# Trading two elementwise jobs between VectorE and GpSimd in the first attention layer: scaling the exponentials, and the last addition of the rotary embedding

### What is the reference?

```python
xn = _layernorm(x)                                   # x: (4, 512, 256)
q, k, v = split_heads(xn @ Wq), split_heads(xn @ Wk), split_heads(xn @ Wv)
q, k = _apply_rope(q, cos, sin), _apply_rope(k, cos, sin)
    # rx1 = x1 * cos - x2 * sin ; rx2 = x1 * sin + x2 * cos
scores = einsum('bhqd,bhkd->bhqk', q, k) / sqrt(128)
attn = softmax(where(causal, NEG_INF, scores), axis=-1)
ctx = einsum('bhqk,bhkd->bhqd', attn, v)
x = x + ctx @ Wo + moe(xn)                           # 64 experts, 6 per token, and a shared one
x = x + second_layer(x)                              # degree-4 polynomial attention and a ternary feed-forward
```

### What does the change do?

In each step, the four multiplications of the exponentials by the reciprocal sums go from GpSimd to VectorE, right behind the reciprocal and ahead of the cosine product of k. The two additions that finish the rotary embedding of q and k go from VectorE to GpSimd, right behind the two sine products. The semaphores are the same as before.

```diff
@@ GpSimd, one step
                     for n, (t, table) in enumerate(((qs, rope_q), (ks, rope_k))):
                         pool.wait_ge(swapped, 2 * (2 * g + n + 1))
                         nc.gpsimd.tensor_tensor(t[:], t[:], table[:, 1, :], ALU.mult).then_inc(crossed, 1)
-                if not isinstance(g, int) or 1 <= g <= STEPS:
-                    pool.wait_ge(inv_rdy, g)
-                    settle(pool)
-                    for qb in range(4):
-                        c, n = QBLOCK[qb]
-                        row = pr[(j - 1) % 2][:, c:c + n]
-                        nc.gpsimd.tensor_scalar(row, row, rl[:, qb:qb + 1], 1.0, ALU.mult, ALU.mult).then_inc(norm_rdy, 1)
+                    for n, (t, s) in enumerate(((qr, qs), (kr, ks))):
+                        pool.wait_ge(scaled, 2 * g + n + 1)
+                        pool.wait_ge(crossed, 2 * g + n + 1)
+                        nc.gpsimd.tensor_tensor(t[:], t[:], s[:], ALU.add).then_inc(roped, 1)
@@ VectorE, one step
                     v.reciprocal(rl[:], lsum[:]).then_inc(inv_rdy, 1)
+                    dve.wait_ge(inv_rdy, g)
+                    for qb in range(4):
+                        c, n = QBLOCK[qb]
+                        row = pr[(j - 1) % 2][:, c:c + n]
+                        v.tensor_scalar(row, row, rl[:, qb:qb + 1], None, ALU.mult).then_inc(norm_rdy, 1)
                 if project:
                     dve.wait_ge(proj_ps, 2 * g + 2)
@@
                 if project:
-                    for n, (t, s) in enumerate(((qr, qs), (kr, ks))):
-                        dve.wait_ge(scaled, 2 * g + n + 1)
-                        dve.wait_ge(crossed, 2 * g + n + 1)
-                        v.tensor_tensor(t[:], t[:], s[:], ALU.add).then_inc(roped, 1)
                     if follows_shared(i, j):
```

### What does the profiler show before the change?

One profiled execution on the slowest core, in us unless ns is written; L12 is line 12 of the kernel. 1 busy time (PEld: TensorE's weight loads), 2 busy tenths in 40 slices (PEclk: granted clock), 3 DMA queues, 4 the chain that ended last, 5 costly groups with the idle time before them and its releaser, 6 DMA issues.

```text
span 1568.8 us, 23655 instructions
## 1 busy us (share of the span) xinstructions
PE 1353.2 (86%) x7496; PEld 976.4 (62%) x7496; DVE 1035.6 (66%) x1712; ACT 719.8 (46%) x1596; POOL 777.0 (50%) x892
## 2 busy tenths in 40 slices
PE   4977879999999999999997788866689989989894
PEld 3756557767776777778885565644545656556552
DVE  5569845655565555567775777745487876787675
ACT  2333244535544444454443364632276474574740
POOL 1237635545455444534235877856265463463533
PEclk9888889999999999999999899987889999999997
DMA  6000032212212112100201223534000000000001
GB/s 222 1 1 1 2 93 71 67 46 91 65 44 92 56 54 75 61 11 1 81 1 41 74 55 47 82 41 41 10 1 1 1 1 1 0 0 0 1 1 53
DMA packets 27919, 62.16 MB, mean 40 GB/s; under 512 B 5649, under 2 KB 12434, under 8 KB 27442
## 3 DMA queue, kind: packets, MB, share of 16 engines
q1 hardware_dynamic: 18818, 38.73, 7.5%
q0 software_dynamic: 7712, 20.98, 7.1%
q10 hardware_dynamic: 1296, 1.36, 0.3%
HBM read 52.66 MB, written 8.39 MB: 39 GB/s over the span
## 4 chain that ended last, share of the span: by engine, by line
PE 23%; issue 10%; DVE 9%; POOL 8%; ACT 4%; DMA 1%; POOLq 0%; DVEq 0%; ACTq 0%
PE ps L1613 5%; POOL grow L496 3%; POOL pr L512 2%; PE ps L1511 2%; PE ps L1454 2%; PE ps L1599 2%; PE ps L1564 2%; PE ps L1315 1%; PE ps L1440 1%; PE ps L1317 1%; PE ps L1316 1%; PE ps L1586 1%; DVE acc L990 1%; POOL pack L583 1%; DMA grow<-expert_rows,slot_now 1%
## 5 line engine op out<-in xcount | busy, mean ns | idle before, releaser
L1511 PE MATMUL ps<-pT,vt 128*128 128x512 f32 (+3 forms) x512 | 164.7, 462 | 68.7 <-DVE pT L1048 66.9
L512 POOL TENSOR_SCALAR pr<-pr,rl 128x128 f32<-128x128 f32 (+3 forms) x256 | 218.8, 867 | 0.1
L505 POOL TENSOR_TENSOR qs<-qs,rope_q 128x512 f32<-128x512 f32 x64 | 82.8, 1293 | 257.9 <-ACT qs L693 243.6
L680 ACT ACTIVATE pr<-ps,nmax 128x128 f32<-128x128 f32 (+3 forms) x256 | 132.1, 524 | 142.4 <-DVE nmax L1005 128.7
L1454 PE MATMUL ps<-kr,qr 128*128 128x128 f32 (+3 forms) x512 | 185.4, 486 | 0.0
L1511 PEld LDWEIGHTS ps<-pT,vt 128*128 128x128 f32 x512 | 99.1, 202 | 132.2 <-DVE pT L1048 73.7
L574 POOL TENSOR_SCALAR_AFFINE_SELECT sq<-sq 128x128 f32<-128x128 f32 (+1 forms) x192 | 86.0, 468 | 142.2 <-ACT sq L744 142.2
L713 ACT COPY ctxT<-ps 128x512 f32<-128x512 f32 x64 | 37.4, 585 | 255.5 <-PE ps L1511 255.5
L1613 PE MATMUL ps<-sq,vaug 128*32 128x512 f32 (+3 forms) x512 | 152.1, 440 | 2.5 <-DVE sq L1209 2.5
L1005 DVE TENSOR_REDUCE nmax<-ps 128x1 f32<-128x128 f32 (+3 forms) x256 | 114.9, 486 | 43.8 <-PE ps L1455 39.4
L1440 PE MATMUL ps<-wo,ctxT 128*128 128x256 f32 x512 | 131.6, 402 | 9.3 <-DVE acc L982 8.6
(11 more groups left out here) (221 smaller groups left out, 3337.2 us busy)
## 6 DMA issues: line engine op xcount, KB each, us to landing
wgu<-in_wgu SPq DMA_DIRECT2D x32, 384.0 KB, 3.3
wraw<-in_wqkv SPq DMA_DIRECT2D x9, 768.0 KB, 4.6
wdn<-in_wdn SPq DMA_DIRECT2D x32, 192.0 KB, 3.4
expert_rows<-eo POOLq DMA_DIRECT2D x32, 128.0 KB, 3.0
acc<-in_x SPq DMA_DIRECT2D x4, 512.0 KB, 6.0
xn_rows<-xn SPq DMA_DIRECT2D x4, 512.0 KB, 3.4
wo<-in_wo SPq DMA_DIRECT2D x8, 256.0 KB, 2.6
grow<-expert_rows,slot_now POOLq DMA_INDIRECT x96, 3.8
```

What stands on the lines that cost most here:

```text
L512: nc.gpsimd.tensor_scalar(row, row, rl[:, qb:qb + 1], 1.0, ALU.mult, ALU.mult).then_inc(norm_rdy, 1)
L680: nc.scalar.activation(pr[(j - 1) % 2][:, c:c + n], ps[:, 3 * 512 + c:3 * 512 + c + n], ACT.Exp, bias=nmax[:, qb:qb + 1], accum_out=lsum[: ...
L1511: last = mm(bank(7, kb * P, S), unit_v[:, kb, hh * HD:(hh + 1) * HD], pT[:, c:c + w], start=n == 0, stop=n == 3)
```

### How long did it take before?

| what | value |
|---|---|
| median of 3 runs | 1579.13 us (1577.1 to 1584.43) |
| span of the profiled execution, first to last instruction | 1568.8 us |
| TensorE matmul busy | 1353.2 us (86%) |
| VectorE busy | 1035.6 us (66%) |
| GpSimd busy | 777.0 us (50%) |
| ScalarE busy | 719.8 us (46%) |
| mean granted TensorE clock | 0.943 |
| scaling of the exponentials on GpSimd (L512) | 256 instructions, 218.8 us |

### What was expected?

The combine stage was to decide, through waits on GpSimd's products and gathers, then VectorE's sums. About 8 us from sixteen steps plus half of two 3 to 4 us savings made about 11: 1568 us, range 1556 to 1582.

### Did it help?

The edit cost 7.9% of the run time.

The changed kernel takes 1696.36 us (median of 4 runs, 1692.72 to 1703.27) against 1578.12 us of the kernel before beside it: 1.0792 times as long, 95% interval 1.075 to 1.0833. It is slower by some 118 us. The span of the profiled execution is 1691.1 us (1568.8 before).

What follows compares the result with a forecast made beforehand.

Steps and rivals of the forecast that it cites:

- The swapped jobs end well before TensorE needs them: Experts stage: TensorE is busy 497.8 of 515 us and the moved jobs finish early, so no change was expected there.
- take 1.2 us, at most 1.9: VectorE, each step: time for the four multiplications gained, priced by columns from one 128x512 multiplication of 0.48 us.
- 0 to 0.7 us a step: VectorE, each step: net saving from losing additions of 1.22 and 0.68 us and gaining four multiplications.
- About 1.0 us less: GpSimd, each step: loses 3.50 us of multiplications, gains two 1.26 us additions; sixteen combine steps at 0.5 us give about 8.
- Twice in the combine stage: Scores begin 7.5 us after a late sine product; 3.8 us afterwards, saving 3 to 4 us, twice, half counted.
- The way in which the change was said to lose: GpSimd's additions, stretched by VectorE, delay q and k: 0.3 us in each of 64 steps, 1598 us; slower had chance 0.13.

### Why was the prediction wrong?

**The main cause.** A gain to 1568 us was forecast, and the kernel lost 118 us, to 1696.36. GpSimd holds up the four multiplications that were moved to VectorE. They take 3.8 us in an expert step, where they were priced at 1.2, since three of the four start while GpSimd is at a sine product or at one of the additions that were moved to it, and end only when that instruction ends: the block of 384 columns took 1.44 us beside a running addition and 0.41 us at its shortest. VectorE's cosine product of k and its copy of the gathered expert tokens stand behind them, and TensorE waits for that copy 69.5 us in the 32 expert steps, against 6.3 us before. With the same change made from multiplications that also write out a row sum, which GpSimd does not hold (475 ns for 256 columns, 473 to 478 in the expert steps, beside the same GpSimd work), the kernel took 1603.82 us, 1.9% (1.3 to 2.5) over the kernel before in place of 7.9%. So some 92 of the 118 us went when the holding went. About 8 of these 92 us are not the holding as such but longer turns of the experts' loop, whose cause is not shown (last section). That form also makes the multiplications themselves slower (0.74 us for 512 columns against 0.47); how much of the remaining 1.9% comes from that was not measured.

The Trainium skill's page "SBUF — State Buffer", section "Who interferes with whom", states a rule for this: VectorE in a 2-port mode and GpSimd share a pair of ports, and "Whoever issues first gets the shared pair for the whole instruction"; the trace agrees where the order is plain (the 384 columns, begun 0.11 us after GpSimd's addition, took 1.44 us against 0.41 and ended after it). The same section leaves the form with an accumulator out of the 2-port modes; that agrees too (0.74 us for 512 columns, never held).

Point by point:

- **"The swapped jobs end well before TensorE needs them", so that nothing was expected in the expert stage: wrong, and the step that cost most.** Only the swapped jobs themselves were looked at, not what stands behind them in VectorE's order. The four multiplications went in ahead of the cosine product of k and the token copy, and the expert steps grew from 490.4 to 570.1 us, 79.7 of the 122.3 us by which the span grew.
- **The four multiplications on VectorE "take 1.2 us, at most 1.9": wrong.** The price was read from one multiplication of 128x512 (0.48 us) at a moment when GpSimd was only issuing a gather (row below). Free, the price is right: the shortest of each of the four blocks sum to 1.5 us (0.29, 0.34, 0.41 and 0.47). Beside GpSimd's work it is 3.8 us in the expert steps and 3.6 us in the combine steps. VectorE did not lose 0 to 0.7 us a step: its scalings took 217.4 us in the execution, where the additions had taken 107.3 (61.6 for q and 45.7 for k).
- **"About 1.0 us less" on GpSimd, worth 8 us in the combine stage: size nearly right, gain absent.** The additions took 1.31 and 1.38 us, 1.26 expected. But in the combine steps the second one now waits 17.5 us for VectorE's late cosine product of k, TensorE waits 26.2 us for VectorE's sum of the outputs (6.0 before), and the same matmuls take 17.3 us longer at a granted clock of 0.86 in place of 0.92: these steps took 278.2 us in place of 254.0. With the multiplications not held, GpSimd's wait is 0.7 us and the clock 0.90, and the steps took 252.0 us, so most of the forecast gain is not there even then.
- **Twice in the combine stage GpSimd's sine product comes late and the scores wait for it; 3 to 4 us were to be saved each time: near.** From the product's end to the scores 4.6 us passed in place of 7.5, so 2.9 us, both times (the second at 1182.72 us of the changed kernel's span).
- **The way in which the change was said to lose, if it did: wrong engine.** GpSimd's additions were to be stretched by VectorE and late. They kept their length (medians 1.31 and 1.27 us), and with the additions alone on GpSimd the expert steps took 491.4 us, as before; that half of the change cost 1.2% (0.4 to 2.0), in the combine steps. The row that was quoted for it, VectorE's addition of 1.22 us beside one of 0.68 us, shows VectorE being stretched: it began at 923.39, within GpSimd's sine product of k (row below, to 924.06). It was VectorE that then suffered. The multiplications alone on VectorE cost 3.7% (3.1 to 4.3).

The two rows of GpSimd before, beside the multiplication of 0.48 us (from 931.28) and the addition of 1.22 us:

```profile
922.78 1.28 POOL L505 TENSOR_TENSOR ks<-ks,rope_k 128x512 f32<-128x512 f32 x1
...
931.10 1.08 POOL L496 DMA_INDIRECT grow<-expert_rows,slot_now  x1 [0.30 <-issue]
```

That the loss is not tied to the token copy alone was shown by putting the held multiplications behind it: the wait for the copy fell to 5.8 us, but TensorE waited 24.8 us for VectorE's sum of the outputs in its place, and the kernel was still 5.8% slower than before (5.4 to 6.2).

The version with multiplications that are not held loses 28.8 us in the expert steps. Of these 17.8 are more of the same wait for the token copy (24.1 us against 6.3), and 11.3 are the same 2700 matmuls taking longer (481.0 us against 469.7) at a granted clock of 0.97 against 0.98. What stays open is why the clock was lower, here and in the combine steps.

### What carries over to other kernels?

The price of a multiplication on VectorE went here with what GpSimd did at that moment: before moving a multiplication by a scalar within SBUF to VectorE, look in the timeline at what GpSimd runs at its new place, and take the price from a row with the same neighbour. Then read on down VectorE's order: the cost of a lengthened instruction was paid, in both orders that were run, by the first one behind it that TensorE waits for. Where VectorE must work beside GpSimd, a form that takes longer but is not held can be the faster one (here 0.74 us in place of 0.47 for 512 columns, and 90 us off the kernel).

### What did the runs show of the hardware that was not expected?

One held instruction can sit through several of GpSimd's. This is rare: one of the 256 multiplications of the changed kernel, and one (3.48 us) where they stand behind the token copy. In a combine step of the changed kernel the multiplication of 128 columns (0.29 us at its shortest) took 4.06 us, as GpSimd ran one after the other:

```profile
973.42 4.06 DVE L1022 TENSOR_SCALAR pr<-pr,rl 128x128 f32<-128x128 f32 x1
...
973.67 1.28 POOL L505 TENSOR_TENSOR qs<-qs,rope_q 128x512 f32<-128x512 f32 x1
974.91 1.27 POOL L505 TENSOR_TENSOR ks<-ks,rope_k 128x512 f32<-128x512 f32 x1
976.13 1.25 POOL L509 TENSOR_TENSOR qr<-qr,qs 128x512 f32<-128x512 f32 x1
```

It ended at 977.48, 0.10 us after the third, though the first of the three began 0.25 us after it had. Coming first did not win here: GpSimd was at the descriptors of a gather when the multiplication began. By the rule of the Trainium skill's page "SBUF — State Buffer" ("Who interferes with whom") the wait would have ended with the instruction that came first, the gather, at 973.66. The measurement differs, and it decides.

At the three turns of the experts' loop the changed kernel took 22.4 us for a step, the kernel before 17.3 to 17.8. That is about 2.5 us a turn beyond the 2.2 us by which the other steps grew. At these turns VectorE sat idle with nothing in the profile to wait for, as here at the first:

```profile
348.57 0.29 DVE L1002 TENSOR_REDUCE nmax<-ps 128x1 f32<-128x128 f32 x1 [3.27 <-issue]
351.01 1.49 DVE L1002 TENSOR_REDUCE nmax<-ps 128x1 f32<-128x256 f32 x3 [2.15 <-issue]
```

The version with later multiplications showed the same (21.8 to 22.0 us), the one with multiplications that are not held did not (18.0 to 18.2 us). In the two that showed it one queue of instruction transfers moved 67 packets, in the others 51 to 53; that VectorE waited for its code there is suggested by that, not shown.
